# The output projection in float16 halves, placed between the levels of a triangular inverse

### Which function is being tuned?

```python
def attention(x):                       # 8 heads of 128, chunks of 64 tokens
    q, k, v, z = split(x @ W_qkvz)      # then a causal convolution of 4 taps and silu on q, k, v
    core = chunk_gated_delta_rule(q, k, v, g, beta)     # one triangular inverse per chunk and head
    h = norm_weight * (core * rsqrt(mean(core * core) + 1e-6)) * silu(z)
    return h.reshape(B, T, 1024) @ W_out                # 1024 x 512, float32
x = x + layernorm(attention(layernorm(x)))              # eps 1e-5
x = x + layernorm(feed_forward(layernorm(x)))
```

### Which lines change?

The weights of the output projection, times the norm's weight, are scaled by their largest magnitude in the setup and stored as a high and a low float16 half in the place of the float32 ones; the scale goes into the epsilon of the layer norm behind. For each half tile ScalarE makes a float16 copy of `hT` and GpSimd the float16 rest. TensorE then takes three products per head (high times high, high input times low weight, low input times high weight). The two pieces of the projection move behind levels 1 and 2 of the inverse.

```diff
+        woh = wo[:, :, :].rearrange("p h n -> p (h n)").bitcast(F16).rearrange("p (h i n) -> p h i n", h=H, i=2)
+        hh = sb("hh", [P, 2, H, P], F16)
...
 # TensorE, main
                 more()
                 rest()
                 more()
-                rest()
...
-                rest()
                 after_all(pe, "T0_ready", n)
                 for lev in range(1, LEVELS):
...
                     more()
+                    if lev < 3:
+                        rest()
...
 # TensorE, tail
-                drained(pe, "hT1", n)
+                after_all(pe, "h_low", n)
                 until_free(pe, "y", n)
                 for h in range(H):
-                    mm = pe.matmul(bank[2][:, :], hT[:, h, :], wo[:, h, :], start=(h == 0), stop=(h == H - 1))
+                    for hi, wi in ((0, 0), (0, 1), (1, 0)):
+                        mm = pe.matmul(bank[2][:, :], hh[:, hi, h, :], woh[:, h, wi, :], start=(h + hi + wi == 0),
+                                       stop=(h == H - 1 and hi == 1))
...
 # ScalarE: c = 1 at the head of the next tile's main, c = 0 behind the second chunk's ws copy
+            def high_half(n, c):
+                drained(act, f"hT{c}", n)
+                cols = slice(c * CH, (c + 1) * CH)
+                act.activation(hh[:, 0, :, cols], hT[:, :, cols], ACT.Copy).then_inc(s["h_high"], 1)
...
+            act.wait_ge(wo_scaled, 1)
+            act.activation(woh[:, :, 0, :], wo_stage, ACT.Copy).then_inc(wo_high, 1)
...
 # VectorE, setup
-            dve.tensor_scalar(wo[:, :, :], wo[:, :, :], nw[:, 0:1], w_half[:, 0:1], ALU.mult, ALU.mult).then_inc(
-                setup["dve"], 1)
+            dve.tensor_scalar(wo_stage, wo[:, :, :], nw[:, 0:1], None, ALU.mult).then_inc(wo_staged, 1)
+            dve.tensor_reduce(wo_inv[:, :], wo_stage, AX.XY, ALU.max, apply_absolute_value=True).then_inc(wo_reduced, 1)
...
+            dve.tensor_scalar(wo_stage, wo_stage, wo_inv[:, 0:1], None, ALU.mult).then_inc(wo_scaled, 1)
...
+            dve.tensor_tensor(woh[:, :, 1, :], wo_stage, woh[:, :, 0, :], ALU.subtract).then_inc(setup["dve"], 1)
...
 # GpSimd, main: one more rest() at its head, ahead of the first level's mask; low_half(n, 0) at its end
                 more()
                 rest()
+                rest()
                 after_all(pool, "unit_diagonal", n)
                 level(1)
...
+            def low_half(n, c):
+                after(pool, "h_high", n, c + 1)
+                cols = slice(c * CH, (c + 1) * CH)
+                pool.tensor_tensor(hh[:, 1, :, cols], hT[:, :, cols], hh[:, 0, :, cols], ALU.subtract).then_inc(
+                    s["h_low"], 1)
...
 # GpSimd, tail
                 output_rstd(n, 1)
                 yield
+                low_half(n, 1)
+                yield
```

More of the change, by code:

```diff
@@ L86 @@
     "A_ready": 2, "unit_diagonal": 1, "L_ready": 5, "U0_ready": 1, "T0_ready": 1, "U_ready": 4,
-    "o_square": 2, "o_var": 4, "o_rstd": 2, "o_scale": 2, "o_norm": 2,
+    "o_square": 2, "o_var": 4, "o_rstd": 2, "o_scale": 2, "o_norm": 2, "h_high": 2, "h_low": 2,
     "y_stats": 2, "y_eps": 1, "y_rstd": 1, "x2_ready": 1,
@@ L147, in build @@
         wo = sb("wo", [P, H, C])
+        woh = wo[:, :, :].rearrange("p h n -> p (h n)").bitcast(F16).rearrange("p (h i n) -> p h i n", h=H, i=2)
+        wo_scale = sb("wo_scale", [P, 1])
+        wo_inv = sb("wo_inv", [P, 1])
+        y_eps0 = sb("y_eps0", [P, 1])
         cw = sb("cw", [P, NCONV, TAPS])
@@ L232, in build @@
         w_reduced = sem("weights_reduced")
+        wo_staged, wo_reduced, wo_scaled, wo_high = (sem(f"output_weights_{x}") for x in ("staged", "reduced", "scaled", "high"))
         setup = {e: sem(f"setup_{e}") for e in ("dve", "act", "pool")}
@@ L287, in split_stage @@
             return qk[:, j % 2].rearrange("p c (h x) t -> p (c h) (x t)", h=2)
+        wo_stage = qk[:, :, :, :, :].rearrange("p b c h t -> p (b c h t)").rearrange("p (h n) -> p h n", h=H)
         def split_halves(j):
@@ L737, in front, with tail @@
                 yield
+            def high_half(n, c):
+                drained(act, f"hT{c}", n)
+                cols = slice(c * CH, (c + 1) * CH)
+                act.activation(hh[:, 0, :, cols], hT[:, :, cols], ACT.Copy).then_inc(s["h_high"], 1)
+            def tail(n, b):
+                high_half(n, 1)
+                yield
             def main(n, t, b, other, last):
@@ L773, in main @@
                         more()
+                    else:
+                        high_half(n, 0)
                     drained(act, f"aw{c}", n)
@@ L789, in _ @@
                 act.activation(split_halves(j)[0], split_stage(j), ACT.Copy).then_inc(w_high, 1)
+            act.wait_ge(wo_scaled, 1)
+            act.activation(woh[:, :, 0, :], wo_stage, ACT.Copy).then_inc(wo_high, 1)
             act.wait_ge(setup["dve"], 7)
-            tiles_of(act, front, main, lambda n, b: iter(()))
+            tiles_of(act, front, main, tail)
             def normalised(g):
@@ L1103, in tail @@
                 after(dve, "y_stats", n, 2)
-                dve.tensor_scalar(yve[:, :], ymv[:, 1:2], LN_EPS, None, ALU.add).then_inc(s["y_eps"], 1)
+                dve.tensor_scalar(yve[:, :], ymv[:, 1:2], y_eps0[:, 0:1], None, ALU.add).then_inc(s["y_eps"], 1)
                 yield
@@ L1172, in _ @@
             dve.tensor_scalar(cw_now[:, :], cw[:, :, HALO], w_scale[:, 0:1], None, ALU.mult)
-            dve.tensor_scalar(wo[:, :, :], wo[:, :, :], nw[:, 0:1], w_half[:, 0:1], ALU.mult, ALU.mult).then_inc(
-                setup["dve"], 1)
+            dve.wait_ge(w_low, SPLITS // 2)
+            dve.wait_ge(w_low_pool, SPLITS // 2)
+            dve.tensor_scalar(wo_stage, wo[:, :, :], nw[:, 0:1], None, ALU.mult).then_inc(wo_staged, 1)
+            dve.wait_ge(wo_staged, 1)
+            dve.tensor_reduce(wo_inv[:, :], wo_stage, AX.XY, ALU.max, apply_absolute_value=True).then_inc(wo_reduced, 1)
+            dve.wait_ge(setup["pool"], 4)
+            dve.tensor_scalar(wo_scale[:, :], wo_scale[:, :], 1e-30, None, ALU.max).then_inc(wo_reduced, 1)
+            dve.wait_ge(wo_reduced, 2)
+            dve.reciprocal(wo_inv[:, :], wo_scale[:, :]).then_inc(wo_reduced, 1)
+            dve.tensor_scalar(y_eps0[:, :], wo_scale[:, :], w_half[:, 0:1], 1e-30, ALU.mult, ALU.max).then_inc(wo_reduced, 1)
+            dve.wait_ge(wo_reduced, 4)
+            dve.tensor_scalar(wo_stage, wo_stage, wo_inv[:, 0:1], None, ALU.mult).then_inc(wo_scaled, 1)
+            dve.reciprocal(y_eps0[:, :], y_eps0[:, :]).then_inc(wo_reduced, 1)
+            dve.wait_ge(wo_reduced, 5)
+            dve.tensor_scalar(y_eps0[:, :], y_eps0[:, :], y_eps0[:, 0:1], LN_EPS, ALU.mult, ALU.mult)
+            dve.wait_ge(wo_high, 1)
+            dve.tensor_tensor(woh[:, :, 1, :], wo_stage, woh[:, :, 0, :], ALU.subtract).then_inc(setup["dve"], 1)
             dve.wait_ge(setup["dve"], 7)
@@ L1333, in main @@
                     pass
+                low_half(n, 0)
             def output_rstd(n, c):
@@ L1358, in _ @@
                 pool.tensor_tensor(low, split_stage(j), high, ALU.subtract).then_inc(w_low_pool, 1)
+            pool.wait_ge(wo_reduced, 1)
+            pool.partition_all_reduce(wo_scale[:, :], wo_inv[:, :], P, bass.bass_isa.ReduceOp.max).then_inc(setup["pool"], 1)
             pool.wait_ge(setup["dve"], 7)
-            pool.wait_ge(setup["pool"], 3)
+            pool.wait_ge(setup["pool"], 4)
             def mean_weight():
```

### Where does the old version spend its time?

One profiled execution on the slowest core, in us unless ns is written; L12 is line 12 of the kernel. 1 busy time (PEld: TensorE's weight loads), 2 busy tenths in 40 slices (PEclk: granted clock), 3 DMA queues, 4 the chain that ended last, 5 costly groups with the idle time before them and its releaser, 6 DMA issues.

```text
span 4936.4 us, 158614 instructions
## 1 busy us (share of the span) xinstructions
PE 4172.5 (85%) x68224; PEld 3481.9 (71%) x68288; DVE 3910.6 (79%) x11146; ACT 2275.4 (46%) x5770; POOL 1100.5 (22%) x1133
## 2 busy tenths in 40 slices
PE   1888888888888888888888888888888988888565
PEld 1777777777777777777777777777777777777333
DVE  4788877887788878877888788887887787778576
ACT  2445444544444444544454445444444445444343
POOL 1222222222222222222222222222222222222100
PEclk9999999999999999999999999999999999999777
DMA  2000000000000000000000000000000000000133
GB/s 103 4 15 15 15 11 13 15 15 11 13 15 15 15 8 15 15 15 9 15 15 15 8 15 15 15 11 13 15 15 12 11 15 15 15 9 21 52 115 111
DMA packets 54810, 106.76 MB, mean 22 GB/s; under 512 B 10720, under 2 KB 10720, under 8 KB 53600
## 3 DMA queue, kind: packets, MB, share of 16 engines
q1 hardware_dynamic: 54112, 96.61, 5.7%
HBM read 63.04 MB, written 33.55 MB: 20 GB/s over the span
## 4 chain that ended last, share of the span: by engine, by line
DVE 42%; PE 42%; ACT 7%; issue 4%; DMA 3%; POOL 2%; SPq 0%; DVEq 0%; ACTq 0%; POOLq 0%
DVE cv L919 17%; PE bank L475 16%; PE bank L630 9%; PE bank L542 6%; DVE S L1051 5%; PE bank L600 3%; PE bank L586 3%; ACT cv L712 3%; PE bank L573 2%; DVE o L1059 2%; DVE uc L1020 2%; DVE qk L848 2%; DVE kdec L978 2%; DVE ys L1034 1%; DMA wq<-x_after_attention 1%
## 5 line engine op out<-in xcount | busy, mean ns | idle before, releaser
L919 DVE SCALAR_TENSOR_TENSOR cv<-raw,cw,cv 128x128 f32<-128x128 f32 x4608 | 1486.8, 394 | 651.8 <-ACT cv L712 651.7
L475 PE MATMUL bank<-xnh,wq 128*128 128x128 f16 x24576 | 1573.3, 222 | 286.5 <-DVE sse L904 114.9
L475 PEld LDWEIGHTS bank<-xnh,wq 128*128 128x128 f16 x24576 | 1413.9, 99 | 393.0 <-DVE sse L904 130.2
L750 ACT ACTIVATE pc<-bank 128x512 f32<-128x512 f32 x320 | 192.8, 602 | 872.3 <-PE bank L542 872.3
L1316 POOL TENSOR_TENSOR lc<-at,cst 128x512 f32<-128x512 f32 x320 | 436.8, 1374 | 302.1 <-DVE at L1002 295.5
L630 PE MATMUL bank<-wo,hT 128*128 128x512 f32 x1024 | 478.4, 622 | 2.3 <-DVE hT L1090 2.3
L712 ACT ACTIVATE cv<-bank,cw_now 128x128 f32<-128x128 f32 x1536 | 437.1, 371 | 91.3 <-DVE qk L848 88.3
L1337 POOL TENSOR_TENSOR orr<-ov,half_neg 128x4 f32<-128x4 f32 x128 | 131.9, 1030 | 1495.2 <-DVE ov L1079 1495.2
L707 ACT ACTIVATE raw<-bank,w_scale 128x512 f32<-128x512 f32 x384 | 264.7, 689 | 317.6 <-PE bank L475 317.6
L542 PEld LDWEIGHTS bank<-tc,lc 64*64 64x64 f32 x10240 | 324.5, 135 | 114.8 <-issue 49.5
L542 PE MATMUL bank<-tc,lc 64*64 64x64 f32 x10240 | 368.3, 221 | 15.8 <-POOL lc L1316 12.0
(11 more groups left out here) (165 smaller groups left out, 6373.3 us busy)
## 6 DMA issues: line engine op xcount, KB each, us to landing
xin<-in_L_attn_x SPq DMA_DIRECT2D x64, 256.0 KB, 2.9
xs<-in_L_attn_x SPq DMA_DIRECT2D x64, 256.0 KB, 2.7
x_after_attention<-xs SPq DMA_DIRECT2D x64, 256.0 KB, 2.0
wq<-x_after_attention SPq DMA_DIRECT2D x16, 1024.0 KB, 5.5
out<-wq SPq DMA_DIRECT2D x16, 1024.0 KB, 4.3
wq<-in_L_attn_W_qkvz SPq DMA_DIRECT2D x4, 2048.0 KB, 26.8
wo<-in_L_attn_W_out SPq DMA_DIRECT2D x1, 2048.0 KB, 8.3
wq<-in_L_ffn_weight SPq DMA_DIRECT2D x1, 1024.0 KB, 5.5
```

The lines of the kernel that those rows point to most:

```text
L475: mm = pe.matmul(bank[BANK[name]][:, i * P:(i + 1) * P], wqh[:, k, h, wi, sel * D:(sel + 1) * D], xnh[:, xi, k, :], start=(k == 0 and wi + ...
L750: empty(f"LT{lev}", act.activation(pc[:, :, :], src, ACT.Copy))
L919: dve.scalar_tensor_tensor(out=c4, in0=src, scalar=cw[:, f + j, tap:tap + 1], in1=c4, op0=ALU.mult, op1=ALU.add).then_inc(s["conv_step"], 1)
```

### How fast was the old version?

| | us |
|---|---|
| time, median of 3 (lowest, highest) | 4940.0 (4938.28, 4940.06) |
| the profiled execution's own time | 4938.36 |
| its span in the profile | 4936.4 |
| TensorE (PE) busy | 4172.5 (85%) |
| VectorE (DVE) busy | 3910.6 (79%) |
| ScalarE (ACT) busy | 2275.4 (46%) |
| GpSimd (POOL) busy | 1100.5 (22%) |
| output projection, L630 on PE | 478.4 |

### Faster or slower?

The kernel now needs 1.4% more time.

The changed kernel takes 5008.89 us (median, 5003.97 to 5010.55) against 4939.14 us for the kernel before, a ratio of 1.0141 (95% interval 1.0124 to 1.0159): 70 us slower. The profiled execution spans 5008.8 us against 4936.4 us.

A forecast was written before the change was run, and what follows sets the result against it. The prediction took TensorE to bound the work. From 4940 us, -19 for the tiles, +17 for the setup and +17 for the clock gave 4955 us, with a range of 4885 to 5020.

The forecast's parts named there:

- TensorE bounds the start of the inverse, and the first level can start about 4 us earlier: Ahead of the inverse: moving the 7.08 us projection away frees its first level, provided GpSimd's first mask is by 2394.4.
- the count: TensorE's queue added forward from 2394.4: inverse products, input products, gate sums and mask, projection; ending near 2410.3.
- The projection in two parts, 5.2 us: Between the inverse's levels: 24 float16 products delay VectorE's read, spending the 4 us again; -0.3 us a tile, about -19 us.
- The setup, +17 us: Before the tiles: one weight scaling becomes two, plus a reduction, copy, subtraction and small steps, with nothing beside them.
- The clock, an allowance of 17 us: Ahead of the first level: TensorE idles almost 3 us more, and the granted clock sometimes falls to 1.2 GHz.
- The other side: In the tiles: the earlier convolution, clear of GpSimd's masks, keeps over 1 us each; near 4880 us; over 0.2% faster: 0.36.

### Why was the prediction right in direction and too small in size?

The forecast was 4955 us, between 4885 and 5020; the changed kernel took 5008.9 us, 54 us above the forecast and inside the range.

The main cause of the measured 70 us is the place of the projection, not its arithmetic. With the products put back ahead of the inverse's first level and everything else of the change kept, the kernel took 4934.4 us, against 5008.9 with the change and 4938.9 before (ratio to before 0.9991, 0.9982 to 1.0001); with the place alone, in float32, it took 5103.4 us. Two waits make the place dear: VectorE's read of the projection, which stands ahead of its read of the gate sums (the running sums of the gates, behind which its convolution stands), and TensorE's idle time ahead of the first level, behind which the clock falls. Moving the read alone behind the gate sums gave 4938.3 us, filling the idle time alone with products that nothing reads 4960.2 us, both 4849.6 us.

In what follows a tile starts when VectorE has finished the low half of its input; an undisturbed tile is one at the full granted clock throughout; 61 tiles of the steady stage are counted.

- **TensorE bounds the start of the inverse, and the first level can start about 4 us earlier.** Right: 3.67 us earlier in undisturbed tiles (8.43 to 4.76 us behind the tile's start). GpSimd's mask, now behind a low half, ended a little late: the count had the first level at 4.51 us (2394.40 in a tile that starts at 2389.89), the trace at 4.76. With the place alone, where no low half stands ahead of the mask, it was 4.39.
- **The projection in two parts, 5.2 us, spends those 4 us again; net -0.3 us a tile, -19 us.** The mechanism was right, that VectorE reads the projection ahead of the gate sums and the rest of the tile hangs on those. The size had the wrong sign: the gate sums came 0.37 us later in undisturbed tiles (21.54 to 21.91), and from there to the tile's end nothing changed (47.67 and 47.66 us). Over 61 tiles that is +22 us (61 x 0.36, from 69.21 to 69.57), a miss of 41 us. The count itself did not give the -0.3: its terms end at 2410.4 in that tile, 0.05 us ahead of the 2410.45 at which VectorE read the projection before. Beyond that it ran by durations at full clock and left no slack at any hand-over: the mask was 0.25 us late, and the two parts took 5.4 us from start to next start (2 x 2.69) instead of 5.2. The read, with nothing to spare, passed every tenth on. VectorE's wait, 2.3 us a tile, is where the first level's gain went.
- The Trainium skill, "TensorE: Matmul & The Clock Gate", section Back-to-back issue gap, gives an isolated product of 512 columns about 216 ns at the full clock, and one in a sustained stream of weight loads and products about 131 ns, so twelve would take an estimated 2.6 or 1.6 us. The trace has 2.69 us: the stream here runs at the isolated figure.
- **The setup, +17 us.** Nearly right: +14.5 us to the first tile.
- **The clock, an allowance of 17 us.** The direction was right, the size too small, and no working stood behind it. Idle time of about 3.1 us ahead of the first level was followed by a fall to the 1.2 GHz level in 45 of 61 tiles; in the kernel before the fall came in 29 tiles, behind the 1.27 us idle ahead of the first input products. What the lower clock takes of the 61 tiles, mean less undisturbed, was 48 us before (61 x (70.00 - 69.21)) and is 72 us now (61 x (70.75 - 69.57)): +24 us by this count. Filling the idle time won back 48.7 us of the whole.
- The same page of the Trainium skill, section HAM oscillation, describes a kernel whose bursts of products are each followed by a wait, so that every burst starts at the lower clock again. The trace agrees in part: the fall comes behind the wait ahead of the first level, but in 45 of 61 tiles and not in every one.
- **Not counted: the end.** The last tile's projection stands alone. From VectorE's write of the projection's input (`hT`) to its read of the result it took 19.5 us instead of 11.0, with GpSimd's low half starting 9.7 us behind ScalarE's copy; with the feed-forward stage that is +12.2 us. The low half stands behind a reduction in GpSimd's queue, and in all five traces with halves GpSimd is idle 7.0 to 7.6 us between the two. The profile shows that idle time only as issue, and its cause is not shown.
- **The other side, that the convolution, started 4 us earlier, keeps over 1 us a tile.** It was blocked by VectorE's read. With the read moved behind the gate sums and the idle time filled, an undisturbed tile fell to 67.68 us, 1.53 us under the kernel before, and the time to 4849.6 us.

The sum: setup 14.5, undisturbed tiles 22.0, lower clock 23.8, end 12.2, together 72.5 us, against 72.4 us between the spans. The forecast 4955 us had 17, -19, 17 and 0. So its direction came from the setup and the clock alone, of which the clock was an allowance; the step that it counted tile by tile came out with the other sign.

What stays open: with the read moved and the idle time not filled, stretches at the lower clock were longer (6.2 us a tile instead of 2.9), because 25 of 63 began already at the tile's start; no run told why they began there. With the products put back, the halves still cost 14.4 us in the setup and 9.7 us at the end; the time came out level since the lower clock took less than before, 26 us (61 x (69.58 - 69.16)) instead of 48, and that was not looked into either.

### What carries over to other kernels?

When work moves off one engine's critical place, look in every other engine's queue for the instruction that reads its result: an in-order queue that still has the read at the old position turns the move into a wait, here 2.3 us a tile, and moving the read is part of the move. A gain that opens an idle gap on TensorE has to be priced with the clock behind the gap. Price place and arithmetic apart: here the place cost 74 us, and the halves in the old place nothing on balance, 24 us in the setup and at the end against as much that the tiles gave back.

### What did the runs show of the hardware?

In the changed kernel an idle time of TensorE of about 3.1 us was followed by the lower clock in 45 of 61 tiles. The 1.27 us of idle time at the start of each tile were followed by it in 29 of 61 tiles of the kernel before, but in 5 of the changed kernel, and a longer idle time later in each tile, about 1.75 us, in none and in one. So the length of the gap just ahead does not tell by itself whether the clock falls; what else decides is not shown here. Products that nothing reads, in a gap of TensorE that was idle anyway, made the kernel faster: 12 products of 2.75 us a tile won 48.7 us.
